# Order of projections and transposes at the head of a quad, with input splitting in fewer VectorE instructions and one semaphore count per normalised head, in an attention and mixture-of-experts kernel

## What was changed

TensorE: at the head of each step the three projections (blocks 0, 1, 2) come first, and then the three blocks of transposes. ScalarE: the three evictions of raw heads come first, then the three of transposed heads. VectorE: the three groups of head statistics stand together, ahead of the last two parts of the output quantisation (except in the first quad of a tile, where these already stood later). Each of the 12 normalised heads now counts its semaphore by itself, and each transpose waits for its own head.

The scaled and quantised input of all four kinds (TQ, TK, TV, TX) is made in one go, in step j = 2 of the tile before; it was three kinds then and TX in step j = 0 (in tile 0 TX still is). The scaling and splitting in two f16 parts take whole blocks with broadcast factors: one instruction of 1,024 elements instead of six of 128, and a product in f32, its f16 part and the difference, each over 768 elements, instead of six and six of 128.

```diff
@@ -132,6 +132,7 @@
         xm = sb("xm", [P, 4, KC, P], BF16)
         xq = sb("xq", [P, 4, KC, P], BF16)
+        xprod = sb("xprod", [P, 4, KC, P])
         xp = sb("xp", [P, 4, 2, KC, P], F16)
...
@@ -504,9 +505,8 @@
                     for h in range(8, 12):
-                        last = pool.tensor_scalar(raw[:, b, h, :], raw[:, b, h, :], rstd[:, b, h:h + 1], shift[:, b, h:h + 1],
-                                                  ALU.mult, ALU.add)
-                    last.then_inc(xhat_pool, 1)
+                        pool.tensor_scalar(raw[:, b, h, :], raw[:, b, h, :], rstd[:, b, h:h + 1], shift[:, b, h:h + 1],
+                                           ALU.mult, ALU.add).then_inc(xhat_pool, 1)
                 t1, j1 = back(t, j, 1)
...
@@ -613,15 +613,11 @@
                 if has(t, j):
                     evac_raw(0)
+                    evac_raw(1)
+                    evac_raw(2)
                 if has(t1, j1):
                     evac_T(0)
-                if has(t, j):
-                    evac_raw(1)
-                if has(t1, j1):
                     evac_T(1)
-                if has(t, j):
-                    evac_raw(2)
-                if has(t1, j1):
                     evac_T(2)
                 if ffn(t - 2) and not last_tile(t - 2) and j == 1:
...
@@ -641,8 +637,9 @@
                 if has(t + 1) and j == 2:
                     act.wait_ge(z_transposed, by(1, t + 1, 1))
-                    act.wait_ge(xx_step, by(8, t, 1))
-                    act.wait_ge(xqkv_step, by(8, t, 1))
+                    if t >= 0:
+                        act.wait_ge(first_xx, 1)
+                    act.wait_ge(xqkv_step, by(9, t, 1))
                     for c in range(KC):
                         last = act.activation(zT[:, c, :], bank[T_BANK[0]][:, c * P:c * P + P], ACT.Identity,
...
@@ -749,27 +745,25 @@
-            def split_input(s, t, tys, k=0):
+            def split_input(s, per, t, a, z, k=0):
+                factors = in_factor[:, a:z, :].unsqueeze(3).broadcast_to([P, z - a, KC, P])
+
+                def product():
+                    dve.wait_ge(s, by(per, t, k))
+                    dve.tensor_tensor(xprod[:, a:z], xq[:, a:z], factors, ALU.mult).then_inc(s, 1)
+
                 def hi():
-                    dve.wait_ge(s, by(8, t, k + 6))
+                    dve.wait_ge(s, by(per, t, k + 1))
                     if s is xqkv_step:
                         dve.wait_ge(proj_done, by(16, t - 1, 8))
                     else:
                         dve.wait_ge(proj_done, by(16, t - 1, 16))
-                    for ty in tys:
-                        for c in range(KC):
-                            last = dve.tensor_scalar(xp[:, ty, 0, c, :], xq[:, ty, c, :], in_factor[:, ty, c:c + 1], None,
-                                                     ALU.mult)
-                    last.then_inc(s, 1)
+                    dve.tensor_copy(xp[:, a:z, 0], xprod[:, a:z]).then_inc(s, 1)
                 def lo():
-                    dve.wait_ge(s, by(8, t, k + 7))
-                    for ty in tys:
-                        for c in range(KC):
-                            last = dve.scalar_tensor_tensor(xp[:, ty, 1, c, :], xq[:, ty, c, :], in_factor[:, ty, c:c + 1],
-                                                            xp[:, ty, 0, c, :], ALU.mult, ALU.subtract)
-                    last.then_inc(s, 1)
-                return hi, lo
+                    dve.wait_ge(s, by(per, t, k + 2))
+                    dve.tensor_tensor(xp[:, a:z, 1], xprod[:, a:z], xp[:, a:z, 0], ALU.subtract).then_inc(s, 1)
+                return product, hi, lo
...
@@ -830,9 +824,8 @@
                     dve.wait_ge(rstd_step, by(44, t, 11 * j + 9))
                     for h in range(4):
-                        last = dve.tensor_scalar(raw[:, b, h, :], raw[:, b, h, :], minus_mean[:, b, h:h + 1], rstd[:, b, h:h + 1],
-                                                 ALU.add, ALU.mult)
-                    last.then_inc(xhat_ready, 1)
+                        dve.tensor_scalar(raw[:, b, h, :], raw[:, b, h, :], minus_mean[:, b, h:h + 1], rstd[:, b, h:h + 1],
+                                          ALU.add, ALU.mult).then_inc(xhat_ready, 1)
...
@@ -865,42 +858,43 @@
                         dve.tensor_tensor(gated_u, gated_u, up_bank(fu, u)[:, 256:512], ALU.mult).then_inc(gated, 1)
-                def scaled_input(ty):
-                    for c in range(KC):
-                        last = dve.tensor_scalar(xs[:, ty, c, :], zT[:, c, :], inv_in[:, 2 * ty + c:2 * ty + c + 1], None, ALU.mult)
-                    return last
-
-
-                xclip = xbinade = xmagic = xpush = xpull = xhi = xlo = nothing
+                def scaled_input(a, z):
+                    inverse = inv_in[:, KC * a:KC * z].rearrange("p (a c) -> p a c", c=KC)
+                    return dve.tensor_tensor(xs[:, a:z], zT[:, :, :].unsqueeze(1).broadcast_to([P, z - a, KC, P]),
+                                             inverse.unsqueeze(3).broadcast_to([P, z - a, KC, P]), ALU.mult)
+
+
+                xclip = xbinade = xmagic = xpush = xpull = xproduct = xhi = xlo = nothing
+                whole = "p a b c -> p (a b c)"
                 def first_inputs():
                     for i, ty in enumerate((TK, TQ, TV)):
-                        scaled_input(ty).then_inc(first_in, 1)
-                        dve.wait_ge(first_in, 8 * i + 1)
+                        scaled_input(ty, ty + 1).then_inc(first_in, 1)
+                        dve.wait_ge(first_in, 9 * i + 1)
                         for part in quantise(first_in, 0, xs[:, ty].rearrange(flat), xm[:, ty].rearrange(flat),
-                                             xq[:, ty].rearrange(flat), 8, 8 * i + 1, nothing):
+                                             xq[:, ty].rearrange(flat), 9, 9 * i + 1, nothing):
                             part()
-                        for part in split_input(first_in, 0, (ty,), 8 * i):
+                        for part in split_input(first_in, 9, 0, ty, ty + 1, 9 * i + 6):
                             part()
-                    dve.wait_ge(first_in, 24)
-                    dve.sem_inc(xqkv_step, 8)
+                    dve.wait_ge(first_in, 27)
+                    dve.sem_inc(xqkv_step, 9)
                 if has(t) and has(t + 1) and j == 2:
-                    whole = "p a b c -> p (a b c)"
                     xclip, xbinade, xmagic, xpush, xpull = quantise(
-                        xqkv_step, t + 1, xs[:, 0:3].rearrange(whole), xm[:, 0:3].rearrange(whole),
-                        xq[:, 0:3].rearrange(whole), 8, 1, nothing)
+                        xqkv_step, t + 1, xs[:, :].rearrange(whole), xm[:, :].rearrange(whole),
+                        xq[:, :].rearrange(whole), 9, 1, nothing)
+                if t == 0 and j == 0:
+                    xclip, xbinade, xmagic, xpush, xpull = quantise(
+                        first_xx, 0, xs[:, TX].rearrange(flat), xm[:, TX].rearrange(flat),
+                        xq[:, TX].rearrange(flat), 6, 1, nothing)
                 if has(t) and j == 0:
-                    xclip, xbinade, xmagic, xpush, xpull = quantise(
-                        xx_step, t, xs[:, 3].rearrange(flat), xm[:, 3].rearrange(flat),
-                        xq[:, 3].rearrange(flat), 8, 1, nothing)
-                    xhi, xlo = split_input(xx_step, t, (TX,))
-
-
-                yhi = ylo = nothing
+                    xproduct, xhi, xlo = split_input(xx_step, 3, t, TX, TX + 1)
+
+
+                yproduct = yhi = ylo = nothing
                 if has(t) and has(t + 1) and j == 3:
-                    yhi, ylo = split_input(xqkv_step, t + 1, (TQ, TK, TV))
+                    yproduct, yhi, ylo = split_input(xqkv_step, 9, t + 1, TQ, TX, 6)
                 due = ffn(t - 2) and j == 0
...
@@ -991,13 +985,12 @@
                 rank_sum()
                 head_stats(0)
+                select()
+                head_stats(1)
+                head_stats(2)
                 if j > 0:
                     push()
-                select()
-                head_stats(1)
-                if j > 0:
                     pull()
-                head_stats(2)
                 select_sum()
                 select_inverse()
...
@@ -1026,6 +1019,7 @@
                 weights_low()
+                yproduct()
                 yhi()
                 if has(t + 1) and j == 0:
...
@@ -1036,17 +1030,15 @@
                 if j == 0:
                     normalise()
-                if has(t) and j == 0:
-                    dve.wait_ge(zT_ready, by(1, t, 1))
-                    scaled_input(TX).then_inc(xx_step, 1)
+                if t == 0 and j == 0:
+                    dve.wait_ge(zT_ready, 1)
+                    scaled_input(TX, TX + 1).then_inc(first_xx, 1)
                 if has(t + 1) and j == 2:
                     dve.wait_ge(zT_ready, by(1, t + 1, 1))
                         first_inputs()
                     else:
```

(47 more changed lines are left out.)

## What the kernel has to compute

```python
def _div_clamp_fp8(x, scale):
    y = jnp.clip(x / scale, -448.0, 448.0).astype(jnp.bfloat16).astype(jnp.float32)
    return y.astype(jnp.float8_e4m3fn).astype(jnp.float32)

def _fp8_linear_pertensor(x, wq, w_scale, in_scale):
    return jnp.einsum('bsi,oi->bso', _div_clamp_fp8(x, in_scale) * in_scale, wq) * w_scale

def attention(hidden, cond, ...):
    ln_out = _ln(hidden, ln_w, ln_b)
    q  = _ln(_fp8_linear_pertensor(ln_out, wq,  wq_scale,  q_in_scale),  qln_w,  qln_b)    # per head of 128
    k  = _ln(_fp8_linear_pertensor(ln_out, wk,  wk_scale,  k_in_scale),  kln_w,  kln_b)
    v  = _fp8_linear_pertensor(ln_out, wv,  wv_scale,  v_in_scale)
    qx = _ln(_fp8_linear_pertensor(ln_out, wqx, wqx_scale, qx_in_scale), qxln_w, qxln_b)
    kx, vx = jnp.split(jnp.einsum('bsi,oi->bso', cond, w_kv_x), 2, axis=-1)
    kx = _ln(kx, kxln_w, kxln_b)
    cat = jnp.concatenate([_gqa(q, k, v), _gqa(qx, kx, vx)], axis=-1)
    return jnp.einsum('bsi,oi->bso', _div_clamp_fp8(cat, proj_smooth), wproj) * (proj_in_scale * proj_w_scale)

x = x + attention(_layernorm(x), ctx, ...)
x = x + moe(_layernorm(x), ...)
```

## The kernel as it stood

| | |
|---|---|
| time, median of 2 runs | 291.73 us (291.64 to 291.81) |
| the profiled execution | 291.96 us, span 290.2 us |
| TensorE (matmul) | 249.2 us busy, 86% |
| VectorE | 226.9 us busy, 78%, 737 instructions |
| ScalarE | 171.4 us busy, 59% |
| GpSimd | 164.2 us busy, 57% |
| chain that ended last | TensorE 47%, VectorE 30%, GpSimd 9%, ScalarE 7% |

### Profiler output for the unedited kernel

One profiled execution on the slowest core, in us unless ns is written; L12 is line 12 of the kernel. 1 busy time (PEld: TensorE's weight loads), 2 busy tenths in 40 slices (PEclk: granted clock), 3 DMA queues, 4 the chain that ended last, 5 costly groups with the idle time before them and its releaser, 6 DMA issues.

```text
span 290.2 us, 6283 instructions; the slowest of 8 cores (289.1 to 290.2 us)
## 1 busy us (share of the span) xinstructions
PE 249.2 (86%) x2071; PEld 183.6 (63%) x2071; DVE 226.9 (78%) x737; ACT 171.4 (59%) x406; POOL 164.2 (57%) x335
## 2 busy tenths in 40 slices
PE   2366898787788778989999989898999979999996
PEld 1124464554545445857677856677776759998995
DVE  6867669999989799897877989996847776786441
ACT  2126479587597848495656767777647486521320
POOL 6539978579395754946647184918475471323141
PEclk9996699999999997999999999999999999999999
DMA  6999999960000400000000001000000000000000
GB/s 111 162 199 248 297 305 235 223 99 2 0 0 5 94 11 0 2 1 2 0 3 0 20 1 38 0 2 2 3 0 18 2 18 2 2 2 2 11 9 18
DMA packets 6576, 15.63 MB, mean 54 GB/s; under 512 B 1104, under 2 KB 3248, under 8 KB 6416
## 3 DMA queue, kind: packets, MB, share of 16 engines
q0 software_dynamic: 2304, 5.24, 12.0%
q1 hardware_dynamic: 4240, 9.98, 11.2%
HBM read 19.60 MB, written 0.52 MB: 69 GB/s over the span
## 4 chain that ended last, share of the span: by engine, by line
PE 47%; DVE 30%; POOL 9%; ACT 7%; issue 5%; DVEq 0%; ACTq 0%; POOLq 0%
PE bank L1238 15%; PE bank L1250 7%; DVE stats L823 7%; PE bank L1191 6%; PE bank L1200 5%; PE bank L1163 4%; PE bank L1319 3%; PE bank L1212 3%; DVE xp L769 2%; PE bank L1363 2%; ACT qkT L560 2%; ACT raw L695 2%; DVE rsum L1057 2%; POOL rstd L500 2%; DVE raw L833 2%
## 5 line engine op out<-in xcount | busy, mean ns | idle before, releaser
L1200 PE MATMUL bank<-w_attn,xp 128*128 128x512 f16 x192 | 54.9, 415 | 10.2 <-DVE xp L769 10.2
L1238 PE MATMUL bank<-xnT,w_up 128*128 128x128 f32 x448 | 55.3, 278 | 1.6 <-DVE gu L866 1.6
L465 POOL TENSOR_TENSOR act_ff<-gu,combs 128x256 f32<-128x256 f32 x28 | 21.3, 762 | 62.5 <-DVE gu L866 50.9
L1238 PEld LDWEIGHTS bank<-xnT,w_up 128*128 128x128 f32 x448 | 52.3, 192 | 3.4 <-DVE gu L866 2.2
L823 DVE BATCH_NORM_STATS2 stats<-raw 128x6 f32<-128x128 f32 x192 | 41.0, 276 | 3.6 <-ACT raw L568 3.4
L1163 PEld LDWEIGHTS bank<-ident,raw 128*128 128x128 f32 x192 | 23.7, 147 | 28.1 <-ACT raw L695 10.9
L598 ACT ACTIVATE cat<-bank,inv_smooth 128x128 bf16<-128x128 f32 x128 | 36.0, 379 | 9.0 <-PE bank L1212 9.0
L1163 PE MATMUL bank<-ident,raw 128*128 128x128 f32 x192 | 31.1, 287 | 11.6 <-ACT raw L695 7.4
L560 ACT ACTIVATE qkT<-bank,vec,ln_scale 128x512 f32<-128x512 f32 x48 | 38.3, 798 | 0.7 <-PE bank L1163 0.5
L568 ACT ACTIVATE raw<-bank 128x512 f32<-128x512 f32 x48 | 29.4, 613 | 15.0 <-PE bank L1200 10.1
L1200 PEld LDWEIGHTS bank<-w_attn,xp 128*128 128x128 f16 x192 | 18.3, 104 | 28.3 <-issue 15.1
(11 more groups left out here) (130 smaller groups left out, 451.4 us busy)
## 6 DMA issues: line engine op xcount, KB each, us to landing
w_attn<-in_w_blocks POOLq DMA_DIRECT2D x12, 256.0 KB, 10.4
w_kv<-in_kv_blocks SPq DMA_DIRECT2D x4, 512.0 KB, 11.1
w_proj<-in_proj_blocks POOLq DMA_DIRECT2D x4, 512.0 KB, 14.0
w_up<-in_w1T SPq DMA_DIRECT2D x1, 1760.0 KB, 16.3
w_up<-in_w3T SPq DMA_DIRECT2D x1, 1760.0 KB, 24.4
w_down<-in_w SPq DMA_DIRECT2D x1, 1664.0 KB, 26.9
xin<-in_x SPq DMA_DIRECT2D x4, 128.0 KB, 4.4
cin<-in_cond SPq DMA_DIRECT2D x4, 128.0 KB, 4.0
```

The source lines that it names most:

```text
L1200: last = nc.tensor.matmul(dst, xp[:, ty, part, c, :], w_attn[:, i, c, :], start=(c == 0 and part == 0), stop=(c == KC - 1 and part == 1))
L1238: last = nc.tensor.matmul(dst, w_up[:, w, c, at:at + P], xnT[:, fu % 2, c, :], start=(c == 0), stop=(c == KC - 1))
```

## A guess before measuring

TensorE bounds some stretches; in others the loop through the other engines sets the pace, with some 20 us of idle time within reach. Sum -5 - 2 + 2.5 = -4.5 us, giving 287.2 us, range 282.5 to 292.0.

## Measured

The edit cost 4.4% of the run time.

| | before | after |
|---|---|---|
| time, median | 291.93 us (291.64 to 293.21, 10 runs) | 305.05 us (304.49 to 318.47, 11 runs) |
| ratio | | 1.044, 95% interval 1.0424 to 1.0457 |
| span of the profiled execution | 290.2 us | 303.3 us |
| instructions of VectorE, busy | 737, 226.9 us | 663, 231.2 us |

The change costs 13 us. (Three of these 11 executions had one die at a much lower clock and took some 318 us; the ratio leaves them out.)

The account below looks back on a forecast made before the run.

Parts of the forecast that it names:

- Two evictions leave the path to the last statistics: In about seven quads paced by the loop through the other engines: 0.7 us gained each, 5 us in all.
- Most of the 7.4 us in which transposes waited for ScalarE would go: TensorE's transposes waiting for ScalarE's normalising: mostly the same time as the evictions' gain, not a second gain.
- The last block of transposes waits 0.3 us for its bank: Third block reuses the first's bank; TensorE stands about 0.3 us in each of 16 quads, roughly 2.5 us cost.
- VectorE's TX work saves 2 us: First quads of tiles 1 to 3: VectorE loses TX quantisation, about 2 us each time, for somewhat longer ones elsewhere.
- the 10.2 us in which TensorE waited for the low part: Waits for the split's low part: only about 2 us go, as the f32 product takes back most of the saving.
- The way to the other side: Scores and softmax 0.6 us later per quad; with stalls, 16 quads lose 0.4 us net each: 298.1 us; over 2% slower 0.06.

## Looking back

### Why the prediction was wrong

The prediction said 287.2 us, with 6% for slower by over 2%; measured were 305.05 us, 4.4% above before.

**The main cause** is the order at the head of a quad. With the new order of TensorE and ScalarE alone the earlier kernel took 303.9 us (3.9% more); with only these orders put back the changed one took 295.25 us (0.8% more). Each engine works through its list in order, and the third projection shares a bank with the first: it waits until ScalarE has emptied that, and ScalarE has the eviction behind four normalisings of 1.7 us in all. In the new order the first block of transposes, whose heads VectorE has long normalised, stands behind that wait. In the middle quads of the first two tiles scores start 4.5 us after the end of normalising, not 3.5, and by the first output projection of the second tile 5.9 of the 13 us are lost (111.9 against 106.0 us). Later quads add to it: in four of them the same distance is 0.7 to 0.9 us longer (9.3 against 8.5 and 8.6 us, 6.8 against 5.9). Moving this one block ahead of the third projection, and its eviction likewise, gave 9.2 of the 13 us back (295.82 us), although that projection still waited 11.3 us in all, against 16.2. So most of that wait can stay if ready work isn't queued behind it. The same move took the last transposes' waits for their bank from 6.2 to 0.3 us, and how the 9.2 us divide between the two was not measured. The Trainium skill says the same of the list (PSUM — Partial Sum Buffer, Engine vs sequencer instructions): matmuls start and complete in program order; the trace agrees, with ready transposes held up for 1.2 us in the quad read most closely.

**A second cost is TensorE's clock.** On the cores of one profiled execution of the changed kernel:

```profile
core 0: 303.3 us, clock 0.966
core 1: 300.1 us, clock 0.983
```

A core of another execution stood at 0.994 and took 298.5 us. In one execution of the earlier kernel cores took 290.2 us at 0.976 and 290.0 at 0.994. So some 8.5 us of the loss are there at an equal clock of 0.994 (298.5 - 290.0), and up to 4.8 us more come on cores with a lower one (303.3 - 298.5). The 4.8 us are a difference between cores; no run held the clock fixed. The granted clock fell twice more than before, near 76 and near 200 us, each time after TensorE had stood at the third projection (on core 7, 2.0 us until 76.97 and 2.0 us until 199.25 us). A third such stop, 2.0 us until 132.99, was followed by no fall on that core, but by one on core 0 of the same execution (2.0 us until 131.85, then 0.50 from 132 to 134 us). The Trainium skill tells of a loop whose waits for DMA throttle the engine again and again (TensorE: Matmul & The Clock Gate, HAM oscillation — how this bites in real kernels); the two added falls here follow added waits for ScalarE.

Step by step:

- *Two evictions leave the path to the last statistics, 0.7 us per quad, 5 us in all.* The direction held, the use didn't. In the quad compared, statistics ended 3.1 us after ScalarE's normalising, not 4.3. But that path no longer set the pace: ScalarE's share of the chain that ended last rose from 7% to 18%, VectorE's fell from 30% to 13%. In that quad the chain ran before from the first eviction to the statistics; now it runs from the scaling of the output over normalising, first eviction, third projection, last transposes and scores to the softmax, and the change makes just this path longer. This is the step that failed: 5 us were counted as gain on the loop that paced the kernel before, and what the same edit does to the next path, with ready transposes behind a waiting projection, was put at nothing.
- *Most of the 7.4 us in which transposes waited for ScalarE would go.* They did, to 0.3 us. But 16.2 us of waits for the first eviction came in their place, 5.2 of them where TensorE had stood before too. The forecast named this wait and took it only for a limit on the gain.
- *The last block of transposes waits 0.3 us for its bank.* The sum had 2.5 us of cost for it. It was 0.48 us in the quad read, 13 waits and 6.2 us in all: two blocks back to back take 1.04 us, not twice 0.60, and ScalarE's third raw eviction stands ahead of the one that frees the bank. Right mechanism, 1.6 times the size.
- *VectorE's TX work saves 2 us.* With only the scaling and splitting in whole blocks, and TX a tile earlier, the earlier kernel took 292.58 us, 1.0005 of before (0.9987 to 1.0022): 2.1 us less of VectorE's busy time, none in the end. Of the 10.2 us in which TensorE waited for the low part about 2 were to go; 9.5 stayed in that run and 8.6 in the changed kernel.
- *Semaphores per head and statistics moved together* had no price in the sum. With these two alone the earlier kernel took 295.11 us, 0.8% more. Which of the two, and why, stays open; the waits that grew hang on VectorE's softmax input and gated units (each from 1.6 us to 2.7 or 2.8), work that the move puts behind the statistics, and on ScalarE's evictions (3.4 to 6.2 us of VectorE's time).
- *The way to the other side* was named: scores 0.6 us later in every quad, with 298.1 us. It was 1.0 us in the quads read, falls of the clock, which stood nowhere in the sum, came on top, and 6% was far too little for it.

### What to carry to other kernels

An operation that waits for another engine should have behind it only work that waits for the same thing or more; count, at the moment when that engine comes free, what each order leaves to do. When an edit shortens the loop that sets the pace, follow it through the next longest one before taking the gain, and look at which buffers its own reordering now hands over in the open. Where a matrix engine stalls more often, read its granted clock per core as well: a saved wait can be lost again there.

### What the hardware showed that was not expected

- The same program on cores of one chip took 298.5 us at a mean granted clock of 0.994 and 303.3 us at 0.966, while the kernel before took 290.0 to 290.2 us at 0.994 and 0.976: the core at 0.976 had a mean of 0.57 from 24 to 36 us and the one at 0.994 had 1.00 there, which doesn't show in the span. In other executions of the kernel before, cores at 0.976 or 0.977 took up to 292.2 us: the mean alone doesn't give the cost.
- Giving the changed kernel's third projection a bank of its own in the first two tiles saved 3.1 us by 109 us, and still the kernel took 305.04 us against 305.05. At a mean clock of 0.966 its cores were some 3 us faster (299.0 to 300.9 against 303.1 to 304.0 us), but its slowest ones stood at 0.948 to 0.955, with a stretch at half clock (113 to 117 us) in which TensorE was busy 4.0 of 4.0 us.
- Three whole-block instructions that depend on each other (0.95, 0.95 and 0.91 us for 768 elements, 2.81 in all) took no less than the two bursts of six that they replace (1.08 and 1.61 us, 2.69 in all).
